# Queries projected with tokens in columns and rotated beside the experts, and keys rotated two tiles at a time

**Trace summary.** One profiled execution on the slowest core, in us unless ns is written; L12 is line 12 of the kernel. 1 busy time (PEld: TensorE's weight loads), 2 busy tenths in 40 slices (PEclk: granted clock), 3 DMA queues, 4 the chain that ended last, 5 costly groups with the idle time before them and its releaser, 6 DMA issues.

```text
span 296.1 us, 6508 instructions
## 1 busy us (share of the span) xinstructions
PE 280.3 (95%) x1712; PEld 244.8 (83%) x1713; DVE 153.5 (52%) x381; ACT 123.0 (42%) x288; POOL 204.2 (69%) x174
## 2 busy tenths in 40 slices
PE   7969985999999999999999999999999999997994
PEld 7545874888878898888989898988989898986993
DVE  2884488898864434333333334343333334343696
ACT  3582064656665343434343433434343433433221
POOL 3489923777778999909979919929916915777760
PEclk9795798899999999999999999999999999999999
DMA  6999993323653362631542742661561134544474
GB/s 197 375 352 356 396 387 129 114 111 119 253 184 101 121 221 68 205 117 54 197 125 74 243 131 69 199 198 54 197 197 55 54 126 113 157 140 133 140 225 146
DMA packets 32384, 50.60 MB, mean 171 GB/s; under 512 B 3057, under 2 KB 27377, under 8 KB 31346
## 3 DMA queue, kind: packets, MB, share of 16 engines
q1 hardware_dynamic: 26704, 30.17, 30.9%
q0 software_dynamic: 5376, 20.19, 21.2%
q10 hardware_dynamic: 290, 0.08, 0.1%
HBM read 28.22 MB, written 22.21 MB: 170 GB/s over the span
## 4 chain that ended last, share of the span: by engine, by line
PE 87%; DVE 6%; ACT 2%; issue 2%; DMA 1%; POOL 1%; ACTq 0%; SPq 0%; DVEq 0%; POOLq 0%
PE bank L879 35%; PE bank L901 18%; PE bank L812 11%; PE bank L888 6%; PE bank L838 4%; PE bank L849 3%; PE bank L841 2%; PE bank L822 2%; PE bank L775 1%; PE bank L753 1%; PE bank L731 1%; PE bank L828 1%; DMA xs<-in_x 1%; PE bank L746 1%; DVE hT L994 1%
## 5 line engine op out<-in xcount | busy, mean ns | idle before, releaser
L879 PE MATMUL bank<-gu_h,parts_j 128*128 x312 | 100.2, 402 | 0.5 <-DVE work_a L1123 0.5
L879 PEld LDWEIGHTS bank<-gu_h,parts_j 128*128 128x128 f32 x312 | 55.7, 189 | 10.6 <-issue 0.7
L879 PE MATMUL bank<-gu_l,parts_j 128*128 x156 | 61.6, 395 | 0.0
L1216 DVE TENSOR_TENSOR parts_j<-bank,parts_j 128x512 fp32r<-128x512 f32 x39 | 27.0, 692 | 65.1 <-ACT parts_j L677 65.1
L901 PE MATMUL bank<-dn_h,parts_j 128*128 x312 | 55.2, 277 | 1.7 <-DVE parts_j L1216 1.7
L901 PEld LDWEIGHTS bank<-dn_h,parts_j 128*128 128x128 f32 x312 | 49.8, 188 | 5.2 <-issue 1.9
L1210 DVE SCALAR_TENSOR_TENSOR work_j<-bank,wrow,work_j 128x512 f32<-128x512 f32 x39 | 29.3, 751 | 46.9 <-PE bank L879 46.9
L682 ACT ACTIVATE work_j<-bank 128x256 f32<-128x256 f32 x39 | 15.0, 385 | 84.1 <-PE bank L901 84.1
L463 POOL TENSOR_TENSOR gu_h<-st_gu,ones 128x2048 fp32r<-128x2048 f32 x7 | 25.2, 3601 | 29.9 <-PE bank L901 29.9
L901 PE MATMUL bank<-dn_l,parts_j 128*128 x156 | 43.2, 277 | 0.0
L437 POOL DMA_INDIRECT rows<-xn,slots_i x32 | 32.2, 1006 | 13.5 <-issue 8.5
(11 more groups left out here) (161 smaller groups left out, 447.4 us busy)
## 6 DMA issues: line engine op xcount, KB each, us to landing
st_gu<-in_w_gu POOLq DMA_DIRECT2D x6, 1024.0 KB, 5.1
rows<-parts_j SPq DMA_DIRECT2D x1, 5304.0 KB, 23.5
xg<-rows SPq DMA_DIRECT2D x39, 136.0 KB, 2.2
given<-parts_j SPq DMA_DIRECT2D x1, 4992.0 KB, 22.6
given<-work_j SPq DMA_DIRECT2D x39, 128.0 KB, 1.7
work_j<-in_w_dn POOLq DMA_DIRECT2D x6, 512.0 KB, 4.2
st_gu<-in_w_gu SPq DMA_DIRECT2D x2, 1024.0 KB, 15.4
work_a<-in_x POOLq DMA_DIRECT2D x4, 512.0 KB, 4.4
```

What stands on the lines that cost most here:

```text
L879: ins = pe.matmul(bank[2 * up + u][:, :], a[:, u, k, :], c, start=(n == 0), stop=(n == 3 * KD - 1))
L1216: dve.tensor_tensor(dT_l[:, u, :, :], bank[4][:, :], dT_h[:, u, :, :].bitcast(F32), ALU.subtract).then_inc(s_dT, 1)
```

**Old kernel.**

| | before |
|---|---|
| time, median of 3 runs | 297.68 us |
| profiled execution | 297.99 us, span 296.1 us |
| TensorE matmul busy | 280.3 us (95%) |
| TensorE weight load busy | 244.8 us (83%) |
| VectorE busy | 153.5 us (52%) |
| ScalarE busy | 123.0 us (42%) |
| GpSimd busy | 204.2 us (69%) |
| chain that ended last | TensorE 87%, VectorE 6%, ScalarE 2%, issue 2% |

**Computes.**

```python
x = X                                   # (8, 256, 256)
xn = layernorm(x)
# attention block on xn
h = layernorm(xn) * ln_w + ln_b
Q, K, V = split(h @ W_in + b_in, 3)     # W_in 256 x 768
Q, K = rope_half(Q), rope_half(K)       # rotates the first 128 of 256 columns
A = sum over the 256 tokens of (K / |K|) * V
s = (A[:, None, :] * Q) @ W_out + b_out + xn
# mixture of experts on xn: 8 experts, the best 2 of each token
gate, up = split(xn @ gate_up[e].T, 2)  # 256 -> 2 x 512
y_e = (silu(gate) * up) @ down[e].T     # 512 -> 256
moe = sum over the two chosen e of share_e * y_e
out = x + s * silu(moe)
```

**Modification.** Keys and values of both tiles of a batch are projected into one bank each. Queries are projected with the weights as the stationary side, two batches (512 tokens) to a matmul, so that they come out with tokens in columns; ScalarE copies them into the space of the input. In the first 16 jobs of the experts ScalarE copies one batch of them back to PSUM, VectorE rotates it in six operations on 64 partitions, and both scale it into high and low parts. VectorE scales the key-value products by the reciprocal norms and adds the two tiles, so that a batch needs two one-column matmuls instead of four, all into one bank. The query transposes are gone. Routing stands ahead of the first rotation on VectorE. Expert 0's weights are loaded before the zero fill, their parts are made in pairs, and ScalarE makes the high parts of expert 1. The input is loaded again after all weights instead of between them. GpSimd normalises 10 of the rows' tiles instead of 12.

```diff
-POOL_TILES = 12
+POOL_TILES = 10
...
-            sp.dma_start(wout[:, :, :], w_out).then_inc(s_wout, 16)
             sp.dma_start(cst[:, C_UPPER:C_ALL], consts[:, C_UPPER:C_ALL]).then_inc(s_cst, 16)
-            sp.dma_start(bout[:, :], b_out.broadcast_to([P, D])).then_inc(s_bout, 16)
+            sp.dma_start(st_gu[:, :, :], w_gu[:, 0, :, :]).then_inc(s_stgu0, 16)
             sp.wait_ge(s_zero, 1)
             sp.dma_start(rows.rearrange("(j p) d -> p j d", p=P),
                          zeros.rearrange("p (a d) -> p a d", a=1).broadcast_to([P, JOBS, ROW])
                          ).then_inc(s_zfill, 16)
-            sp.dma_start(st_gu[:, :, :], w_gu[:, 0, :, :]).then_inc(s_stgu0, 16)
+            sp.dma_start(wout[:, :, :], w_out).then_inc(s_wout, 16)
+            sp.dma_start(bout[:, :], b_out.broadcast_to([P, D])).then_inc(s_bout, 16)
...
+                first_factors(n)
...
+                    pool.wait_ge(s_second_hi, FIRST_PARTS if staged is st_dn else FIRST_GU)
                 else:
                     pool.wait_ge(s_st, 16 * (e - 1))
-                high(hi[:, e % RW, :, :], staged)
-                if staged is not st_dn and e == 1:
-                    pool.wait_ge(s_scat_hi, 16 * NT)
-                    pool.sem_inc(s_all, 1)
...
+            pool.wait_ge(s_scat_hi, 16 * NT)
+            pool.sem_inc(s_all, 1)
...
-                if e >= E - XA_PIECES:
-                    input_again(e - (E - XA_PIECES))
+            for n in range(XA_PIECES):
+                input_again(n)
...
+            def queries_out(g, m):
+                act.wait_ge(s_qp, KD * g + m + 1)
+                act.wait_ge(s_xn_act, min(4 * g + 4, NT - POOL_TILES))
+                past(act, s_xn, 4 * g + 4 - (NT - POOL_TILES))
+                act.activation(q_raw[:, 2 * g:2 * g + 2, m, :], bank[4 + m][:, :].rearrange("p (b c) -> p b c", b=2),
+                               ACT.Copy).then_inc(s_qc, 1)
...
+                if b >= B - 2:
+                    for n in range(2):
+                        high_part(1, 2 * (b - B + 2) + n)
...
+            for j in range(2 * B):
+                b, u = j // 2, j % 2
+                hidden(j, u)
+                if u == 0:
+                    raw_queries(b)
+                turned(j + 2, u, bank[7])
+                silu(j + 1, 1 - u)
+                if u == 1:
+                    mixed_high(b)
+                result(j, u, b)
+            with act.Fori(B, (JOBS - 3) // 2) as i:
...
+            def project(b):
+                for n, (o, lo, hi) in enumerate(((k_bank(b), D, 2 * D), (v_bank(b), 2 * D, 3 * D))):
+                    past(pe, (s_right, s_kv)[n], b - 1)
+                    for u in range(TPB):
+                        for k in range(KD):
+                            for m, (a, c) in enumerate(((hT_h, win_h), (hT_l, win_h), (hT_h, win_l))):
+                                ins = pe.matmul(o[:, u * D:(u + 1) * D], a[:, b, u, k, :], c[:, k, lo:hi],
+                                                start=(k == 0 and m == 0), stop=(k == KD - 1 and m == 2))
+                    ins.then_inc(s_kvp, 1)
+            def queries(g, m):
+                past(pe, s_qc, KD * (g - 1) + m + 1)
+                for k in range(KD):
+                    for n, (a, c) in enumerate(((hT_h, win_h), (hT_l, win_h), (hT_h, win_l))):
+                        ins = pe.matmul(bank[4 + m][:, :], c[:, k, m * P:(m + 1) * P], a[:, 2 * g:2 * g + 2, :, k, :],
+                                        start=(k == 0 and n == 0), stop=(k == KD - 1 and n == 2))
+                ins.then_inc(s_qp, 1)
+            def mix(b):
+                pe.wait_ge(s_kv, b + 1)
+                for k in range(KD):
+                    ins = pe.matmul(bank[7][:, KD * b + k:KD * b + k + 1], ksum[:, b % 2, k * P:(k + 1) * P],
+                                    ones[:, 0:1], start=True, stop=True)
+                ins.then_inc(s_mix, 1)
             turn_h(4)
+            keep_warm(bank[5][:, 0:P], 5)
             logits(1)
             turn_h(5)
             logit_rows(0)
             turn_h(6)
+            turn_h(7)
+            keep_warm(bank[5][:, 0:P], 4)
             logits(2)
-            turn_h(7)
             logit_rows(1)
-            keep_warm(bank[6][:, 0:P], 2)
+            pe.wait_ge(s_wl, KD)
+            queries(0, 0)
             logits(3)
             logit_rows(2)
-            keep_warm(bank[5][:, 0:P], 2)
+            queries(0, 1)
             logit_rows(3)
...
+            project(0)
+            project(1)
+            queries(1, 0)
+            rank()
+            queries(1, 1)
+            queries(2, 0)
+            queries(2, 1)
+            project(2)
+            queries(3, 0)
+            pe.wait_ge(s_ranks, 1)
+            mix(0)
+            project(3)
+            queries(3, 1)
+            mix(1)
+            for b in range(4, B - 1):
+                project(b)
+                mix(b - 2)
+            pe.wait_ge(s_jobs, 1)
+            this, nxt = expert(0), expert(1)
+            project(B - 1)
+            mix(B - 3)
+            pe.wait_ge(s_qc, KD * B // 2)
+            turn(0, 0, 0, bank[4])
...
+            def rotate(b):
+                w = b % 2
+                past(dve, s_rope, b)
+                dve.wait_ge(s_kvp, 2 * b + 1)
+                here = by_half(k_bank(b)[:, :])[:, :, :, 0:QTR]
+                rs = bank[0][:, 0:D].rearrange("p (u h f) -> p u h f", u=TPB, h=2)
+                for o, c in ((rc, C_COS), (rs, C_SIN)):
+                    tab = cst[:, c:c + TPB * QTR].rearrange("p (u a f) -> p u a f", u=TPB, a=1)
+                    ins = dve.tensor_tensor(o, here, tab.broadcast_to([P, TPB, 2, QTR]), ALU.mult)
                 ins.then_inc(s_rot, 1)
-                dve.wait_ge(s_rot, t + 1)
-                dve.tensor_tensor(qk[:, w, u, :, 0:QTR], rc[:, u, :, 0:QTR], rs[:, :, QTR:HALF], ALU.subtract)
-                dve.tensor_tensor(qk[:, w, u, :, QTR:HALF], rc[:, u, :, QTR:HALF], rs[:, :, 0:QTR],
-                                  ALU.add).then_inc(s_rope, 1)
-            def products(b, w):
-                dve.wait_ge(s_rope, TPB * (b + 1))
-                dve.wait_ge(s_right, TPB * (b + 1))
-                past(dve, s_mix, b)
-                for u in range(TPB):
-                    ins = dve.tensor_tensor(kv[:, u, :], bank[3 + 3 * u][:, 0:D], qk[:, w, u, 1, :], ALU.mult)
+                dve.wait_ge(s_rot, b + 1)
+                past(dve, s_prod, b - 1)
+                dve.tensor_tensor(kr[:, w, :, 0, 0:QTR], rc[:, :, 0, :], rs[:, :, 1, :], ALU.subtract)
+                dve.tensor_tensor(kr[:, w, :, 1, 0:QTR], rc[:, :, 1, :], rs[:, :, 0, :], ALU.add).then_inc(s_rope, 1)
...
+            def products(b):
+                w = b % 2
+                dve.wait_ge(s_kn, b + 1)
+                dve.reciprocal(krec[:, :], knorm[:, :]).then_inc(s_krec, 1)
+                dve.wait_ge(s_krec, b + 1)
+                past(dve, s_kv, b)
+                dve.wait_ge(s_kvp, 2 * b + 2)
+                for u, o in enumerate((kv[:, :], v_bank(b)[:, D:2 * D])):
+                    ins = dve.scalar_tensor_tensor(o, v_bank(b)[:, u * D:(u + 1) * D], krec[:, u:u + 1],
+                                                   kr[:, w, u, :, :].rearrange("p h c -> p (h c)"),
+                                                   ALU.mult, ALU.mult)
                 ins.then_inc(s_prod, 1)
                 dve.wait_ge(s_prod, b + 1)
+                past(dve, s_mix, b - 1)
+                dve.tensor_tensor(ksum[:, w, :], v_bank(b)[:, D:2 * D], kv[:, :], ALU.add).then_inc(s_kv, 1)
...
+            def turn_queries(b, step):
+                if step == 0:
+                    dve.wait_ge(s_raw, b + 1)
+                    dve.tensor_tensor(qc[0:QTR, :], low_side, cos_t, ALU.mult)
+                    dve.tensor_tensor(qs[0:QTR, :], low_side, sin_t, ALU.mult).then_inc(s_turn1, 1)
+                elif step == 1:
+                    dve.wait_ge(s_turn1, b + 1)
+                    dve.tensor_tensor(low_side, high_side, sin_t, ALU.mult)
+                    dve.tensor_tensor(high_side, high_side, cos_t, ALU.mult).then_inc(s_turn2, 1)
+                else:
+                    dve.wait_ge(s_turn2, b + 1)
+                    dve.scalar_tensor_tensor(low_side, low_side, -1.0, qc[0:QTR, :], ALU.mult, ALU.add)
+                    dve.tensor_tensor(high_side, high_side, qs[0:QTR, :], ALU.add).then_inc(s_qrot, 1)
...
+            for j in range(2 * B):
+                b, u = j // 2, j % 2
+                hidden(j, u)
+                turned(j + 2, u, bank[7])
+                turn_queries(b, 2 * u)
+                product(j + 1, 1 - u)
+                if u == 0:
+                    turn_queries(b, 1)
+                else:
+                    mixed_low(b)
+            with dve.Fori(B, (JOBS - 3) // 2) as i:
...

```

More of the change, by code:

```diff
@@ L70 @@
 C_JOB = C_GRID + E * NT
-C_ALL = C_JOB + JOBS * E
+C_COST = C_JOB + JOBS * E
+C_SINT = C_COST + S
+C_ALL = C_SINT + S
 def chain(eng, sem):
@@ L623, in norms @@
```

(175 more changed lines are left out.)

142 lines of the change are left out of this document (60 added, 82 removed).

**After the run.** Change in run time: +0.87%.

| | before | after |
|---|---|---|
| median of 11 runs each | 296.48 us (292.99 to 302.97) | 297.43 us (296.56 to 298.81) |
| ratio, 95% interval | | 1.0087 (1.0059 to 1.0116) |
| profiled execution | 297.99 us, span 296.1 us | 296.94 us, span 295.1 us |

A forecast was written before the change was run, and what follows sets the result against it. The kernel was taken as bound by projection, then by token rows arriving for the experts behind the scatters. Job 4's turn at about 98.5 instead of 100.34 us, less perhaps 1 us of clock, was summed to 295.8 us, range 292 to 299.

The forecast's parts named there:

- every later job and the gathers move along with job 4's turn: Experts after job 4 and the gathers behind expert 6: all move along with job 4's turn, in sum 1 to 2 us earlier.
- 292 us would follow: Routing ahead of the scatters: with slots 4 us earlier instead of about 49 us, the kernel takes 292 us.
- Scatters as the wall: Before job 4: its load waits for all 32 GpSimd scatters, a chain not shortened, so its turn comes at about 98.5 us.
- the end of the projection: TensorE before the experts: projection ends at about 78 instead of 85 us.
- The sum of dropped transposes and mix columns: TensorE's projection: drops 4.0 us of query transposes and 3.2 us of mix, and roughly halves VectorE's rotation that TensorE waited for.
- the forecast's 1.27 us each: GpSimd before job 4: 32 scatters issued at 1.27 us each, from 49.3 to 92.3 us.
- The slots were put at 49 us: Routing: new query, warm-up and projection matmuls stand ahead of the rank matmuls; slots come at 49 us instead of 48.4.
- The cost of the clock: TensorE at job 4's turn: new idle of 4 to 5 us in front may cost 1 us in a lower clock.
- The rotation of queries beside the experts: During the experts: costs VectorE and ScalarE some 1 to 2 us per job of 4.8 us, with no wait of TensorE.

**Why the prediction was wrong.**

The forecast was 295.8 us, 1 to 2 us faster. Measured were 297.43 us and a ratio of 1.0087 (1.0059 to 1.0116). The time lies in the range of 292 to 299 us; the direction was wrong.

**The main cause.** The change does bring the experts forward. The mark is job 4's turn, TensorE's transpose of the rows of job 4, the first step that needs a load held until all 32 scatters have landed: against a trace of the kernel before with a span of 295.0 us it comes 7.0 us earlier (91.62 instead of 98.62 us). All of it is given back before the end, in three places that the forecast did not hold or held too small: TensorE's clock falls behind its wait for job 4's rows (2.0 us), each of the jobs behind takes 4.853 instead of 4.780 us (2.1 us over 28 jobs), and a burst of input loads holds up the last store that the final gathers wait for (2.6 us). The gathers then start at 244.62 instead of 244.95 us and end the kernel as before (spans 295.1 and 295.0 us).

With three edits made together (every old tile at its old address, the input loads spread again, 16 idle matmuls in TensorE's wait) the changed kernel took 292.31 instead of 297.43 us, 0.65% under the kernel before (ratio 0.9935, 0.9885 to 0.9985). One by one the idle matmuls gave 295.08 us, the spread loads 295.24, the old addresses 296.00. No single one carries the outcome. The evidence for the three is not equally strong. The burst is the firmest: without it the gather followed the store after 2.59 or 2.60 us in five traces (three of the kernel before, one of them shifted), with it after 4.17 to 5.18 us in five. The clock's part was taken out in the kernel with the idle matmuls alone (2.99 us for twelve matmuls instead of 4.62) but not in the trace with all three edits (4.21 us). The period was back at 4.780 us with the old addresses alone, but 4.833 us with all three edits. So the three terms are read from one trace of each kernel and do not add up exactly over the variants. Why the ratio came out at 1.0087 and not at 1 no trace shows; on record is only that the mean granted clock was 0.970 to 0.976 in all eleven runs of the changed kernel and at least 0.985 in the six shortest of 25 runs of the kernel before. Other parts of the change, as the new order of the first loads or GpSimd's smaller share of tiles, were not run alone.

**The step that failed** was that every later job and the gathers move along with job 4's turn as one piece. The forecast even said that 292 us would follow if the slots, the addresses that the scatters need, were ready 4 us earlier. They came 4.4 us earlier than in its trace (44.0 instead of 48.4 us), and 297.43 us followed. That the time still lies in the stated range is luck: a gain at the scatters larger than forecast and losses behind them that it did not hold cancelled. Two parts of the diff behind job 4 were passed over:

- The four loads of the input, 2 MB, went behind the last weights in one burst instead of between them. They were issued at 232.97 to 236 us and kept the DMA engines busy for 92 to 100% of the time from 236 to 242 us. The store of expert 6's last job, issued at 239.44 us, was followed by the first gather 5.18 us later instead of 2.60. With the loads spread again it was 2.59 us. The Trainium skill, "DMA: Bandwidth & Descriptors", section "SWDGE vs HWDGE vs iDMA", says that GpSimd's and SyncE's DMAs feed different queues of the same engines, which take turns between them; the trace is in line with it, since a store from SyncE became late beside loads issued by GpSimd.
- New tables and a longer small tile moved the tiles that hold the experts' stationary parts by 2080 bytes, so that they start 32 bytes further on in a block of 2048 bytes (worked out from the sizes in the code). In the unchanged kernel a shift of the same tiles by 32 bytes, nothing else, took the period from 4.780 to 4.853 us, and the changed kernel with every old tile at its old address was back at 4.780. Each of the 24 projection matmuls of a job costs some 3 ns more.

**Scatters as the wall: right, with the sizes off.** The forecast put the end of the projection at 78 us and job 4's turn at 98.5. Job 0's gate matmuls, which follow the projection, began at 71.24 us, and the turn came at 91.62. The sum of dropped transposes and mix columns left out the idle time and low clock ahead of 50 us: from 40 to 50 us TensorE was busy 10.00 instead of 6.42 us. TensorE's wait of 4.06 us in front of the turn was as forecast (4 to 5 us), and it ended with the landing of the load that follows the last of the 32 scatters. From the first issue to the last these take 42.0 and 41.5 us (49.34 to 91.36 before, 45.00 to 86.49 us after), so 1.34 to 1.36 us each on the average; the forecast's 1.27 us each holds for most of them but leaves out the longer ones. The slots were put at 49 us since new matmuls stand ahead of the ranks on TensorE; they came at 44.0. Those matmuls ran at the full clock (granted 1.00 over 20 to 50 us), where the kernel before had 0.66 over 20 to 30 and 0.83 over 30 to 40 us. The trace that the forecast used was also late: in a second trace of the same kernel the scatters began at 46.51 instead of 49.34 us, so the chain gained only 1.5 us on that one.

**The cost of the clock: half of what it was, and lost in the sum.** The forecast allowed 1 us for the idle. It was 4.62 - 2.76 = 1.9 us in the twelve matmuls behind it alone. With the wait cut to 2.75 us they took 2.99 us, and over the traces of the changed kernel and its variants a longer wait stands ahead of a longer time for them: 4.21 us behind 3.13, 4.55 to 4.62 behind 4.06 to 4.09, and 5.17 behind 5.40 to 5.59 us. The sum was also wrong by its own terms: a turn 1.8 us earlier (98.5 instead of 100.34) less 1 us for the clock makes 0.8 us, not 1 to 2. And it started from 297.68 us, the median of three runs, where eleven gave 296.48 us.

**The rotation of queries beside the experts: right.** Between 100 and 120 us VectorE was busy 13.63 instead of 7.34 us, 1.5 us more per job, and TensorE stayed busy for all 20 us. The changed kernel with the old addresses had this work too and a period of 4.780 us.

**What to carry to other kernels.**

A lead won early is only worth what is left of it where the end is made: follow it through the trace from mark to mark (a turn, a store, a gather) before forecasting that it arrives, and price each moved transfer by who shares the DMA engines with it at its new time. When a wait cannot be shortened, try filling it: here 16 idle matmuls shortened the twelve behind it from 4.62 to 2.99 us. Moving useful work into the wait would be the next thing to try; no run here did. When tiles are added, put them last and compare the matmul intervals of the two traces: the starts of tiles moved the period of a loop that nobody edited, though putting them back did not restore it every time.

**What the runs showed of the hardware that was not expected.**

- The interval between fp32r matmuls changed with where tiles start in SBUF: in the kernel before, moving the gathered rows, the work tile and the stationary parts by 32 bytes took the down matmuls of 256 columns from 113.4 to 116.7 ns apart. Over the changed kernel and its variants, ahead of the wait for job 4's rows, they stood 113 ns apart with the stationary parts at their old place in a block of 2048 bytes, 117 with them 32 bytes further on and 119 with them 64 bytes further on (places worked out from the sizes in the code). Other tiles moved along each time, so the rule is not known; a multiple of 64 bytes is not it, since a shift by 64 keeps it and the interval grew.
- Behind that wait the interval can change and then holds. With all old tiles at their old addresses it was 113.4 ns in one kernel (period 4.780 us) and 118.0 in the one that also had the spread loads and the idle matmuls (4.833 us), and 118.0 with the small tile of 526 columns too, each to the end of the experts; 32 bytes further on it stayed at 116.7. There is one trace of each, and what picks the value stays open.
- Single gathers landed late and came onto the chain that ends the kernel: one took 5.22 us from issue to landing, against a median of 3.1, in the changed kernel, and one 4.86 us in the second trace of the kernel before. In the changed kernel's variants it was 3.36 to 5.68 us, and with all three edits no landing stood on the chain.
